# Twelve idle TensorE products ahead of two groups of transposes in a graph-network kernel

**Trace summary.** How to read it: one execution, slowest core, us unless ns; L and a number is a source line. 1 busy time by engine, 2 the same in 40 slices (tenths; PEclk the granted TensorE clock), 3 DMA queues, 4 the chain that set the end, 5 groups by cost and what they waited for, 6 DMA issues and landing times.

```text
span 443.7 us, 7299 instructions
## 1 busy us (share of the span) xinstructions
PE 430.8 (97%) x2234; PEld 355.3 (80%) x2234; DVE 412.4 (93%) x975; ACT 368.8 (83%) x741; POOL 189.2 (43%) x187
## 2 busy tenths in 40 slices
PE   8799989999999999999999999999999999999987
PEld 6677867788888888888888888888888788877867
DVE  5789988999999999999999999999999999799966
ACT  4557649798889898998989899898999898798864
POOL 2414327361562635437272543727264525522210
PEclk9899999999999999999999999999999999999989
DMA  8500030030303012030302103030201200000001
GB/s 324 198 18 0 1 120 2 0 118 25 120 25 118 1 41 103 24 120 24 120 0 75 70 25 118 26 119 3 105 38 44 98 2 24 1 25 0 27 24 48
DMA packets 7670, 26.35 MB, mean 59 GB/s; under 512 B 848, under 2 KB 1360, under 8 KB 5584
## 3 DMA queue, kind: packets, MB, share of 16 engines
q1 hardware_dynamic: 7632, 25.90, 15.9%
HBM read 21.70 MB, written 4.19 MB: 58 GB/s over the span
## 4 chain that ended last, share of the span: by engine, by line
PE 83%; DVE 7%; ACT 3%; issue 2%; DMA 2%; POOL 2%; DVEq 0%; ACTq 0%
PE X L1571 18%; PE G L1691 6%; PE R L1551 4%; PE R L1553 4%; PE R L1552 4%; PE Z L1553 4%; PE Z L1551 4%; PE Z L1552 4%; PE G L1553 3%; PE G L1551 3%; PE G L1552 3%; PE X L1625 3%; PE G L1711 2%; PE IN L1551 2%; PE HN L1551 2%
## 5 line engine op out<-in xcount | busy, mean ns | idle before, releaser
L305 POOL TENSOR_TENSOR hT_lo<-hT,hT_hi 128x512 fp32r<-128x512 f32 x43 | 57.6, 1340 | 119.0 <-ACT hT_hi L444 65.3
L1571 PE MATMUL X<-A_ring,nat_hi 128*128 128x512 f32 x192 | 77.3, 403 | 1.4 <-DVE nat_lo L1011 1.3
L1571 PE MATMUL X<-A_ring,nat_lo 128*128 128x512 f32 x192 | 75.3, 392 | 0.0
L323 POOL TENSOR_TENSOR y<-h2n,wa 128x1024 f32<-128x1024 f32 x14 | 38.4, 2740 | 28.5 <-ACT h2n L500 28.5
L1571 PEld LDWEIGHTS X<-A_ring,nat_hi 128*128 128x128 f32 x192 | 36.1, 188 | 10.8 <-DVE nat_lo L1011 2.9
L456 ACT CAST agg_hi<-X 128x512 fp32r<-128x512 f32 x48 | 28.1, 584 | 19.6 <-PE X L1571 19.5
L1571 PEld LDWEIGHTS X<-A_ring,nat_lo 128*128 128x128 f32 x192 | 36.1, 188 | 7.5
L538 ACT ACTIVATE e_mid<-e_mid,nmax 128x512 f32<-128x512 f32 x56 | 40.8, 734 | 0.0
L490 ACT ACTIVATE IN<-IN,outer_in 128x512 f32<-128x512 f32 x48 | 32.1, 669 | 8.1 <-DVE IN L1034 8.0
L1026 DVE SCALAR_TENSOR_TENSOR rv<-tr,HN 128x512 f32<-128x512 f32 x48 | 32.7, 681 | 6.5 <-ACT tr L474 6.3
L474 ACT ACTIVATE tr<-R,bias 128x512 f32<-128x512 f32 x48 | 33.4, 696 | 5.0 <-PE R L1553 3.8
(11 more groups left out here) (182 smaller groups left out, 1271.8 us busy)
## 6 DMA issues: line engine op xcount, KB each, us to landing
adj_raw<-in_adj SPq DMA_DIRECT2D x16, 1024.0 KB, 4.9
x_ring<-in_x SPq DMA_DIRECT2D x16, 256.0 KB, 2.7
out_x<-out_sb SPq DMA_DIRECT2D x8, 256.0 KB, 2.0
out_x<-inner_in SPq DMA_DIRECT2D x7, 256.0 KB, 2.0
inner_in<-in_inner SPq DMA_DIRECT2D x1, 384.0 KB, 6.1
outer_in<-in_outer SPq DMA_DIRECT2D x1, 325.0 KB, 5.6
out_x<-inner_in SPq DMA_DIRECT2D x4, 64.0 KB, 1.7
```

The lines of the kernel that those rows point to most:

```text
L305: pool.tensor_tensor(hT_lo[s][:], held(s, i - max(s - 1, 0))[:], hT_hi[s][:].bitcast(F32), ALU.subtract).then_inc(lo_done[s], 1)
L323: pool.tensor_tensor(y[:], h2n[:].rearrange("p c (o d) -> p c o d", o=1).broadcast_to([P, C, 2, D]), wa[:].rearrange("p (o t) d -> p o t d ...
L1571: mm = pe.matmul(X[:], part[s][:, c], A_ring[:, (k - s) % RING, c], start=(c == 0 and part is nat_hi), stop=(c == C - 1 and part is nat_lo))
```

**Timings so far.**

- time, median of 3 runs: 443.7 us (442.55 to 444.8)
- the profiled execution's own time / its span: 446.68 / 443.7 us
- TensorE busy: 430.8 us, 97%
- VectorE busy: 412.4 us, 93%
- ScalarE busy: 368.8 us, 83%
- GpSimd busy: 189.2 us, 43%
- mean granted TensorE clock: 0.992
- chain that ended last: TensorE 83%, VectorE 7%, ScalarE 3%, issue 2%, DMA 2%, GpSimd 2%

**Task.**

```python
def gru_cell(inp, h):
    i_r, i_z, i_n = jnp.split(inp @ w_ih.T + b_ih, 3, axis=-1)
    h_r, h_z, h_n = jnp.split(h @ w_hh.T + b_hh, 3, axis=-1)
    r, z = jax.nn.sigmoid(i_r + h_r), jax.nn.sigmoid(i_z + h_z)
    n = jnp.tanh(i_n + r * h_n)
    return (1.0 - z) * n + z * h

A = (adj != 0).astype(x.dtype)                     # [16, 512, 512]
h = jnp.maximum(_layernorm(x), 0.0)                # [16, 512, 128]
for i in range(3):
    h = gru_cell(jnp.einsum('bst,bsd->btd', A, h @ weight[i]), h)
x = x + h
h = jnp.maximum(_layernorm(x), 0.0) @ W.T
e = (h @ a1)[:, :, None] + (h @ a2)[:, None, :]
e = jnp.where(e >= 0, e, 0.2 * e)
att = softmax(jnp.where(adj > 0, e, -9e15), axis=2)
x = x + jnp.einsum('bij,bjo->bio', att, h)
```

**Patch.** Two helpers are added and called once each. `fill_first(7)` puts seven 128x128 products of the identity with itself into bank IN, between the first graph's last product from its state and the turns of the second graph's input. `fill_last(5)` puts five of them into bank HN, between the projection of graph 13 and the turns of the last but one softmax. It waits for a VectorE step of iteration 17 that reads HN. The next real product into each bank starts it anew.

```diff
@@ -1528,6 +1528,17 @@
+            def fill_first(n):
+
+                for _ in range(n):
+                    pe.matmul(IN[:, 0:P], ident[:], ident[:], start=True, stop=True)
+
+            def fill_last(n):
+
+                pe.wait_ge(rv_done, through(17, 2))
+                for _ in range(n):
+                    pe.matmul(HN[:, 0:P], ident[:], ident[:], start=True, stop=True)
+
@@ -1771,6 +1782,7 @@
             from_state(0, 0, 0, HN)
+            fill_first(7)
             turn_input(1, 1)
@@ -2024,6 +2036,7 @@
             weighted_sum(17, 1, 2, 4)
             project(17, 1)
+            fill_last(5)
             turn_prob(18, 2, 0)
```

**Predicted.** TensorE, busy for 97% of the span, was taken to bound the kernel. The sum was 443.7 - 1.3 (start) - 0.9 (end) = 441.5 us, stated as 441.6 us, between 440.4 and 443.2.

**Effect.** Run time stayed within half a per cent, down by 0.32%.

| | before | after |
|---|---|---|
| time, median (range) of 9 runs each | 443.0 us (442.51 to 444.8) | 441.92 us (441.57 to 442.07) |
| ratio after / before | | 0.9968, 95% interval 0.9955 to 0.9981 |
| profiled execution: own time / span | 446.68 / 443.7 us | 441.58 / 439.8 us |
| mean granted clock of it | 0.992 | 1.000 |

The change gains about a third of a per cent. By the two medians that is 1.1 us, by the ratio 1.4 us. The range of the times also shrinks, from 2.3 us to 0.5 us. The spans of the two traced executions differ by 3.9 us, nearly three times the ratio's gain.

A forecast was written before the change was run, and what follows sets the result against it.

The forecast's parts named there:

- The step that failed: Both places: the clock stays up, so the half-clock stretches of 3.46 us at 0.56 and 4.00 us at 0.61 go.
- the 0.9 us for the end: Ahead of the last but one softmax's turns: 1.56 us at most, 0.9 us counted, as VectorE and ScalarE do not go faster.
- The size at the start: Second graph's turns: TensorE gains 1.5 us; 1.3 us counted because ScalarE's cast, ending at 19.15, holds the first gate's tanh.
- The gain at the start reaches the end: After the second graph's turns: TensorE has hardly any wait afterwards, so the 1.3 us should reach the end.
- The products cost nothing: Both waits: seven products, about 1.7 us, fit into 2.34 us; five fit between 425.1 and 426.32; neither should delay real work.
- The way to the slower side: Both places: clock still falls, five late products push the last-but-one softmax back 0.3 us, time 444.0 us; chance of slower 0.04.
- the first term of the sum: Start, second graph's turns kept at full clock: 1.3 us subtracted from 443.7 us.

**Why the prediction was close, and which step failed.**

**What the change does.** Before, TensorE idles 2.3 us ahead of the second graph's turns, and in about half of the executions its clock then falls from 2.4 to 1.2 GHz: 36 of 64 executions had a mean granted clock under 0.999, and all three traces with a mean of 0.996 or less show the fall at this place. Such a fall costs 1.3 to 1.6 us. Seven idle products fill the wait and take the fall away: none of 21 executions of the changed kernel was under 0.999. This is the main cause of the gain. With the early seven products alone the kernel took 441.82 us; with both groups, in another session, 441.80 us; with the late five alone 443.51 us, against 443.47 us with none. Two traces show the price by itself: one of the kernel before that fell only at the start and had no late transfer spanned 441.4 us, that of the changed kernel 439.8 us.

**The step that failed: one trace was taken for every execution.** The prediction read two half-clock stretches from one trace and subtracted both in full, 1.3 + 0.9 us. That traced execution was an unusual one: only 5 of 64 later ones had a mean clock as low as its 0.992, and it took 446.68 us where the median was 443.0. In a second trace of the same unchanged kernel the end kept its clock, with the same 0.68 and 1.38 us of idling ahead of the same turns. Of four traces without the five late products three kept the clock there, and with the early seven alone at most two of 12 executions can have fallen at the end. So the late falls are rare, and the 0.9 us for the end was a gain for the odd execution and next to nothing for the median: 441.80 us with the late five, 441.82 us without. A median takes in a fall that more than half of the executions have and leaves out one that few have, and one trace can't tell which is which. What could be seen beforehand were the times: a spread of 442.55 to 444.8 us, and a profiled execution 3 us over the median.

**The size at the start was right where the clock falls.** The prediction allowed 1.5 us on TensorE and took 0.2 off for ScalarE's cast. Measured to the next wait that both kernels share, the loss was 1.34 us in the first trace of the kernel before. In the second it was 1.57 us, and 1.53 us in that of the late five alone. The first had 0.56 of the full clock in the 3.46 us and the other two 0.52, so the loss follows the clock: 3.46 x 0.44 is 1.52 and 3.46 x 0.48 is 1.66, and 0.1 to 0.2 us of each is absorbed by the other engines.

**The size at the end was near.** 0.9 us was expected, less than the 1.56 us of slowed TensorE time, because VectorE and ScalarE release part of that work. From the projection to the last write it took 17.19 us with the fall and 16.12 us without: 1.07 us.

**The gain at the start reaches the end.** 1.34 us were gained at 39 us into the traces, and nothing behind took them back. The spans of the second trace of the kernel before and of the changed kernel differ by 1.6 us, and 1.57 us of that had arisen by 39 us. That step held.

**The products cost nothing.** Seven took 1.72 us and left 0.79 us idle, where some 1.7 and 0.7 were expected. For five the prediction gave 1.27 us and read a fit between 425.1 and 426.32 us, which is only 1.22 us. They took 1.28 us and still ended 0.1 us ahead of the output that releases the turns, because by the trace the first of them began at 422.08, 0.16 us before the projection's modelled end at 422.24. The way to the slower side, a clock that falls in spite of the products or a softmax pushed back, was seen in no execution or trace of the changed kernel.

**The two traces exaggerate.** Their spans differ by 3.9 us. 1.38 us of that is a load of 256 KB that landed after 5.0 us in place of 2.6 us, at 56 us into the kernel before. A trace of the kernel without the seven early products had it too (4.8 us); a second trace of the kernel before did not (2.5 us).

**Why the miss did not show in the total.** The predicted 441.6 us was to be compared with 443.7 us, the median of three runs. The median of nine was 443.0, so the gain forecast was 2.1 us and the measured one 1.1 us by the medians, 1.4 us by the ratio. Later executions put it higher: 443.6 us was the median of 64 of the kernel before, 441.81 us that of 21 of the kernel after, a gain of 1.8 us. Of these 1.5 us lie in the span, close to the first term of the sum. Another 0.3 us lie outside it, where the prediction had nothing, and they take part of the place of the 0.9 us for the end. That the total came so near is in part luck.

**What the clock makes of the same wait.** In two executions of the kernel before TensorE did the same work and idled alike, 0.68 and 1.38 us, ahead of the last but one softmax's turns, and the clock fell in one and held in the other. The Trainium skill ("TensorE: Matmul & The Clock Gate", Part 1) says that the monitor's activity window is free-running and does not reset when a kernel starts. By that rule the same idling can end either way, and the traces agree: 1.09 us for the turns in one execution, 0.63 us in the other. Whether the phase is the reason was not tested here.

**Late transfers and the instruction queue.** Behind the first 20 us, every transfer of the seven traces that came more than 0.7 us late had a packet of the instruction queue (0.02 MB) in its time. Of 84 loads of x two had one and took 4.8 and 5.0 us; the other 82 took 2.4 to 3.1 us. Of 133 stores five had one and took 1.9, 2.4, 2.8, 3.1 and 4.1 us; the others took 1.7 to 2.1 us. Not every transfer beside such a packet was late: six of eight loads of the adjacency took their usual 4.8 to 5.2 us. The packet beside the load at 54.5 to 56.4 us ran at 48.6 to 49.5 us in the three traces with the seven early products, and at 53.1 to 58.4 us in the four with three or none of them. That would make this late load rarer with the products. But no run moved the packet by itself, so this is a coincidence on record and not a shown cause.

**What stays open.** Of the 28 executions of the kernel before at full clock, six had spans of 440.9 us or more (up to 441.5), and of the 31 full-clock executions with all seven early products none had. Late transfers of 1.1 to 1.4 us are the likely cause, since two kinds were seen, a load of x and a last store, but none of these six was traced. Also untraced are the two executions at 0.998 and 0.992 with the early seven alone. That their fall lay at the end is only inferred from its absence in the 21 executions that had the late five too, and the size fits badly: their spans of 441.9 and 442.3 us are 2.0 and 2.4 us longer than the others', where the traced fall at the end cost 1.07 us. Why 0.3 us went outside the span isn't known either. It went with seven early or five late products and not with three. The first trace of the kernel before has a packet of the instruction queue 2.2 us behind its span and had 3.0 us outside it, the second has none there and had 2.1 us.

**What to carry to other kernels.**

Where TensorE waits ahead of work on the path, idle products that end before the wait does can keep the clock at no cost; here seven of 0.25 us in a wait of 2.3 us were worth 1.3 to 1.6 us whenever the clock would have fallen. Price such a change by the share of executions that fall (for a median, by whether it is more or less than half), read from the mean granted clock of every timed execution, and not by the one trace at hand. When the profiled execution's own time stands well above the median, look first for what is special to it: a clock that fell, or a transfer that landed late; for the latter, look whether a packet of the instruction queue ran beside it.

**What the runs showed of the hardware.**

- The fall of the clock is a matter of chance for one and the same program: behind 2.34 us of idling it came in roughly half of the executions, behind 0.68 and 1.38 us with 1.16 us of work between them only rarely.
- With three products, which left 1.68 us idle, 5 of 12 executions were under 0.999; with seven, which left 0.79 us, none of 21 with the late five there too, and two of 12 without them.
- The same load of 256 KB, issued at 54.5 to 56.4 us, took 2.4 to 2.7 us in five traces and 4.8 to 5.0 us in two others. Those two are the ones in which a packet of the instruction queue ran during it, and 1.4 and 1.1 us of delay still stood at 424 us.
